# Router logits from attention sums and tokens, with the router weights folded into the output weights

## The diff under test

The logits of a token were formed from the normalised rows: 4 transposes for 256 rows (`x1t`), an eviction, then `lg` with `wgate` doubled. Now they are formed before the norm. The layer norm subtracts a mean and multiplies by one factor per row, so the order of the experts in a row follows from `(x + attn @ W_O) @ Wc`, with `Wc` the router weights less their column means; the factor is applied to the differences of the largest logits (`dlt`). `x @ Wc` comes out of the projection `kr` of the batch, in rows of its weights that were zero. `attn @ (W_O @ Wc)` uses the turned attention that `wo` uses, and the two are added in PSUM by a matmul with columns of the identity. `W_O @ Wc` is made once, in the first batch (`wt`, `wg`); the column means (`gm`) are made before the first projections. `kr_part` is held twice. The norm stands eight steps later, and `SCATTERS_FROM` goes from tile 10 to 8.

```diff
-PLAN = [dict(at=[0, 2, 10, 12], wo=[4, 8, 14, 16], ot=[6, 18]),
-        dict(x1t=[0, 2, 10, 12], lg=[4, 8, 16, 18], ot=[6, 14], x_t=[20, 22]),
+PLAN = [dict(at=[0, 2, 12, 14], wo=[8, 10, 22], lg=[4, 16, 20], ot=[6, 18]),
+        dict(wo=[0], lg=[2], ot=[6, 14], x_t=[20, 22]),
...
-RSTD_AT, NORM_AT, ROUTE_AT, EXP_AT, GATES_AT, POS_AT = 20, 22, 44, 46, 47, 56
+RSTD_AT, NORM_AT, ROUTE_AT, EXP_AT, GATES_AT, POS_AT = 27, 30, 44, 46, 47, 56
+WG_JOBS = {10: ("wt", 0), 14: ("wg", 0)}
-LAST_JOBS = {3 * PER_G + 16: ("at", 0), 3 * PER_G + 18: ("at", 1)}
+LAST_JOBS = {3 * PER_G + 16: ("at", 0), 3 * PER_G + 18: ("at", 1), 3 * PER_G + 20: ("lg", 0)}
...
-PROLOGUE = [("x_t", 0), ("x_t", 1), ("x_t", 2), ("x_t", 3), ("c_t", 0), ("kr", 0), ("c_t", 1), ("kr", 1),
+PROLOGUE = [("gm", 0), ("x_t", 0), ("x_t", 1), ("x_t", 2), ("x_t", 3), ("c_t", 0), ("kr", 0), ("c_t", 1), ("kr", 1),
...
-        ("tile", 0), ("ot", 7), ("norm", 0),
+        ("tile", 0), ("lg", 1), ("ot", 7), ("norm", 0),
         ("tile", 1), ("at", 2), ("at", 3),
-        ("tile", 2), ("wo", 2), ("wo", 3),
-        ("tile", 3), ("x1t", 0), ("x1t", 1), ("norm", 1),
-        ("tile", 4), ("lg", 0),
-        ("tile", 5), ("lg", 1), ("x1t", 2),
-        ("tile", 6), ("x1t", 3), ("route", 0),
-        ("tile", 7), ("lg", 2), ("rk", 0), ("gates", 0),
-        ("tile", 8), ("lg", 3), ("place", 0),
-        ("tile", 9), ("route", 1), ("send", 0),
-        ("tile", 10), ("rk", 1), ("gates", 1),
-        ("tile", 11), ("place", 1),
-        ("tile", 12), ("send", 1)]
-TAIL += [step for k in range(PLAN_STAGES) for step in (("tile", 13 + k), ("plan", k))]
+        ("tile", 2), ("route", 0), ("lg", 2), ("wo", 2),
+        ("tile", 3), ("wo", 3), ("rk", 0), ("gates", 0),
+        ("tile", 4), ("lg", 3), ("place", 0),
+        ("tile", 5), ("norm", 1), ("send", 0),
+        ("tile", 6), ("route", 1),
+        ("tile", 7), ("rk", 1), ("gates", 1),
+        ("tile", 8), ("place", 1),
+        ("tile", 9), ("send", 1)]
+TAIL += [step for k in range(PLAN_STAGES) for step in (("tile", 10 + k), ("plan", k))]
...
-SCATTERS_FROM = 10
+SCATTERS_FROM = 8
...
-                    elif kind == "x1t":
-                        pe.wait_ge(s_x1, b * 8 + 2 * n + 2)
+                    elif kind == "gm":
+                        pe.wait_ge(s_wkr, 16 * 2)
+                        pe.wait_ge(s_setup, 2)
                         for dt in range(DT):
-                            for t in range(2):
-                                mm = nc.tensor.transpose(misc[:, (dt * 2 + t) * P:(dt * 2 + t + 1) * P],
-                                                         z[:, b % 2, 2 * n + t, dt * P:(dt + 1) * P], ident[:])
+                            mm = nc.tensor.matmul(misc[:, 0:QUAD], ones[:], wgate[:, dt, :],
+                                                  start=dt == 0, stop=dt == DT - 1)
+                    elif kind == "wt":
+                        for nt in range(DT):
+                            for kt in range(DT):
+                                mm = nc.tensor.transpose(misc[:, (nt * DT + kt) * P:(nt * DT + kt + 1) * P],
+                                                         wo[:, kt, nt * P:(nt + 1) * P], ident[:])
+                    elif kind == "wg":
+                        pe.wait_ge(taken["gm"], 1)
+                        pe.wait_ge(taken["wt"], 1)
+                        for kt in range(DT):
+                            for nt in range(DT):
+                                mm = nc.tensor.matmul(misc[:, kt * QUAD:(kt + 1) * QUAD],
+                                                      wo_t[:, nt, kt * P:(kt + 1) * P], wgate[:, nt, :],
+                                                      start=nt == 0, stop=nt == DT - 1)
                     elif kind == "lg" and n % 2 == 0:
+                        pe.wait_ge(taken["at"], b * 4 + n + 2)
                         if b == 0:
-                            pe.wait_ge(s_setup, 6)
-                        pe.wait_ge(taken["x1t"], b * 4 + n + 2)
+                            pe.wait_ge(taken["wg"], 1)
                         for m in range(2):
                             for dt in range(DT):
                                 to = QUAD * (2 * m + dt)
-                                mm = nc.tensor.matmul(misc[to:to + QUAD, 0:2 * P], wgate[:, dt, :],
-                                                      attn_t[:, m, dt, :], start=True, stop=True)
+                                nc.tensor.matmul(misc[to:to + QUAD, 0:2 * P], wgo[:, dt, :],
+                                                 attn_t[:, m, dt, :], start=True, stop=dt > 0)
+                        for m in range(2):
+                            to, of = QUAD * 2 * m, QUAD * (n + m)
+                            mm = nc.tensor.matmul(misc[to:to + QUAD, 0:2 * P], ident[:, of:of + QUAD],
+                                                  kr_part[:, b % 2], start=False, stop=True)
...
                     if (kind, n) == ("kr", 0):
-                        pe.wait_ge(s_setup, 3)
+                        pe.wait_ge(s_setup, 5)
...
+                act.wait_ge(s_zero, 1)
+                act.dma_start(wgate[:, :, 0:E], wg.rearrange("(t p) n -> p t n", p=P)).then_inc(s_wkr, 16)
                 act.wait_ge(s_zero, 2)
                 act.dma_start(wkr[:, :, DH:DH + DR], w_kr.rearrange("(t p) n -> p t n", p=P)).then_inc(s_wkr, 16)
...
+                    elif kind == "gm":
+                        total_of = misc[:, 0:E].unsqueeze(1).to_broadcast([P, DT, E])
+                        nc.vector.scalar_tensor_tensor(wgate[:, :, 0:E], total_of, -1.0 / D, wgate[:, :, 0:E],
+                                                       ALU.mult, ALU.add).then_inc(taken[kind], 1)
+                        dve.wait_ge(taken[kind], 1)
+                        nc.vector.tensor_copy(wkr[:, :, 0:E], wgate[:, :, 0:E]).then_inc(s_setup, 1)
...
-                    nc.vector.tensor_tensor(dlt[:, ts], top[:, ts], top[:, ts, 0:1].to_broadcast(sh),
-                                            ALU.subtract).then_inc(s_dexp, 1)
+                    step(nc.vector.tensor_tensor(dlt[:, ts], top[:, ts], top[:, ts, 0:1].to_broadcast(sh), ALU.subtract))
+                    dve.wait_ge(s_rstd, part(b, h))
+                    nc.vector.scalar_tensor_tensor(dlt[:, ts], dlt[:, ts], 2.0, rstd[:, ts].to_broadcast(sh),
+                                                   ALU.mult, ALU.mult).then_inc(s_dexp, 1)
...
-                dve.wait_ge(s_wkr, 16)
+                dve.wait_ge(s_wkr, 16 * 2)
                 for to, of in ((0, 1), (1, 0)):
                     nc.vector.tensor_copy(wkr[:, :, DH + DR + to:QUAD:2],
                                           wkr[:, :, DH + of:DH + DR:2]).then_inc(s_setup, 1)
+                evac("gm", 0, 0, PROLOGUE)
```

More of the change, by code:

```diff
@@ L155 @@
 SCORES_AT, PROJ_RING_AT, HOLDER = score_ring()
-ACT_TAKES = ("x_t", "c_t", "v", "at", "x1t")
-LATE = ("at", "wo", "x1t", "lg", "rk")
+ACT_TAKES = ("x_t", "c_t", "v", "at", "wt")
+LATE = ("at", "wo", "lg", "rk")
 NEXT = ("x_t", "c_t", "kr", "v")
-JOBS = {"proj": 8, "ot": 8, "at": 4, "wo": 4, "x1t": 4, "lg": 4, "rk": 1, "x_t": 4, "c_t": 2,
+JOBS = {"proj": 8, "ot": 8, "at": 4, "wo": 4, "lg": 4, "rk": 1, "gm": 1, "wt": 1, "wg": 1, "x_t": 4, "c_t": 2,
         "kr": 3, "v": 4}
-PROLOGUE = [("x_t", 0), ("x_t", 1), ("x_t", 2), ("x_t", 3), ("c_t", 0), ("kr", 0), ("c_t", 1), ("kr", 1),
+PROLOGUE = [("gm", 0), ("x_t", 0), ("x_t", 1), ("x_t", 2), ("x_t", 3), ("c_t", 0), ("kr", 0), ("c_t", 1), ("kr", 1),
             ("proj", 0), ("kr", 2), ("proj", 1)]
@@ L167 @@
 TAIL = [("pv", 0), ("wo", 0), ("pv", 1), ("wo", 1), ("pv", 2), ("acc", 7),
-        ("tile", 0), ("ot", 7), ("norm", 0),
+        ("tile", 0), ("lg", 1), ("ot", 7), ("norm", 0),
         ("tile", 1), ("at", 2), ("at", 3),
-        ("tile", 2), ("wo", 2), ("wo", 3),
-        ("tile", 3), ("x1t", 0), ("x1t", 1), ("norm", 1),
-        ("tile", 4), ("lg", 0),
-        ("tile", 5), ("lg", 1), ("x1t", 2),
-        ("tile", 6), ("x1t", 3), ("route", 0),
-        ("tile", 7), ("lg", 2), ("rk", 0), ("gates", 0),
-        ("tile", 8), ("lg", 3), ("place", 0),
-        ("tile", 9), ("route", 1), ("send", 0),
-        ("tile", 10), ("rk", 1), ("gates", 1),
-        ("tile", 11), ("place", 1),
-        ("tile", 12), ("send", 1)]
-TAIL += [step for k in range(PLAN_STAGES) for step in (("tile", 13 + k), ("plan", k))]
-TAIL += [("tile", n) for n in range(13 + PLAN_STAGES, TAIL_TILES)]
-TAIL_ACC = (("at", 2), ("wo", 2), ("x1t", 0), ("lg", 0), ("x1t", 2), ("lg", 2), ("lg", 3))
-SCATTERS_FROM = 10
+        ("tile", 2), ("route", 0), ("lg", 2), ("wo", 2),
[7 more added lines that the diff above has]
+TAIL += [step for k in range(PLAN_STAGES) for step in (("tile", 10 + k), ("plan", k))]
+TAIL += [("tile", n) for n in range(10 + PLAN_STAGES, TAIL_TILES)]
+TAIL_ACC = (("ot", 7), ("at", 3), ("wo", 2), ("rk", 0), ("rk", 1))
+SCATTERS_FROM = 8
 def banks_before(sequence):
@@ L355, in layer @@
         latent = sb("latent", [P, S], where=A)
```

(47 more changed lines are left out.)

## The computation

```python
# 4 sequences of 1024 tokens, D = 256, 16 heads, all float32
attn = softmax(clip(Q @ K.T, -80, 80) / sqrt(24), causal) @ V      # latent projections, rope
x = layernorm(x + attn @ W_O)                                       # x1
logits = x @ Wg                                                     # 8 experts
probs, idx = top_k(softmax(logits), 2)
ffn = sum over the 2 experts of prob * (relu(x @ W1[e] + b1[e]) @ W2[e] + b2[e])
x = layernorm(x + ffn)
```

## Baseline

| | |
|---|---|
| time, median of 3 runs (lowest to highest) | 810.73 us (810.26 to 812.12) |
| profiled execution: time / span | 811.02 us / 809.3 us |
| busy: PE, DVE, ACT, POOL | 749.9, 503.5, 465.8, 280.1 us |
| chain that ended last: PE, DVE, ACT, issue | 80%, 8%, 5%, 4% of the span |
| mean granted PE clock | 0.984 |

### One profiled run, no edit

One profiled execution on the slowest core, in us unless ns is written; L12 is line 12 of the kernel. 1 busy time (PEld: TensorE's weight loads), 2 busy tenths in 40 slices (PEclk: granted clock), 3 DMA queues, 4 the chain that ended last, 5 costly groups with the idle time before them and its releaser, 6 DMA issues.

```text
span 809.3 us, 18837 instructions
## 1 busy us (share of the span) xinstructions
PE 749.9 (93%) x5787; PEld 432.1 (53%) x5787; DVE 503.5 (62%) x1502; ACT 465.8 (58%) x881; POOL 280.1 (35%) x444
## 2 busy tenths in 40 slices
PE   6898999999999999999999889999999999999960
PEld 3323333433333433333443223889999999999950
DVE  2565565787765687765777897556663333334656
ACT  2768658558668657757666666343434344343444
POOL 2132132041356141266131276123554222222444
PEclk9999999999999999999999999999999999999995
DMA  6002800001013000013000013956889877768826
GB/s 166 1 2 70 295 1 2 1 1 28 14 40 132 1 1 16 19 41 104 9 2 1 1 53 105 322 171 190 270 270 287 258 247 205 222 208 277 275 94 234
DMA packets 61761, 93.89 MB, mean 116 GB/s; under 512 B 10272, under 2 KB 32640, under 8 KB 61536
## 3 DMA queue, kind: packets, MB, share of 16 engines
q1 hardware_dynamic: 53792, 73.74, 30.3%
q0 software_dynamic: 6480, 17.83, 5.8%
q10 hardware_dynamic: 1392, 1.12, 0.5%
HBM read 69.45 MB, written 23.22 MB: 115 GB/s over the span
## 4 chain that ended last, share of the span: by engine, by line
PE 80%; DVE 8%; ACT 5%; issue 4%; POOL 1%; DMA 1%; DVEq 0%; SPq 0%; POOLq 0%; ACTq 0%
PE scores L733 17%; PE scores L819 15%; PE scores L831 15%; PE acc L753 13%; ACT p_sb L867 4%; PE scores L665 4%; PE misc L682 3%; DVE p_sb L1160 2%; PE misc L670 2%; PE misc L659 2%; PE scores L806 2%; PE misc L639 1%; DVE fst L1343 1%; PE misc L634 1%; DVE p_sb L1339 1%
## 5 line engine op out<-in xcount | busy, mean ns | idle before, releaser
L867 ACT ACTIVATE p_sb<-scores 128x1024 f32<-128x1024 f32 (+3 forms) x384 | 295.4, 816 | 141.4 <-PE scores L733 141.3
L1160 DVE TENSOR_SCALAR p_sb<-p_sb 128x1024 f32<-128x1024 f32 (+3 forms) x384 | 228.5, 609 | 100.2 <-ACT p_sb L867 97.0
L1412 POOL TENSOR_SCALAR_AFFINE_SELECT p_sb<-p_sb 128x256 f32<-128x256 f32 x256 | 111.9, 450 | 293.8 <-DVE p_sb L1160 293.5
L733 PE MATMUL scores<-heads 32*128 32x512 f32 (+3 forms) x1536 | 178.8, 534 | 22.2 <-ACT p_sb L867 19.1
L753 PE MATMUL acc<-p_sb,v_aug 128*17 128x512 f32 (+3 forms) x1536 | 161.9, 494 | 0.2 <-POOL p_sb L1412 0.2
L968 ACT ACTIVATE x_t<-scores,b_t 128x128 f32<-128x128 f32 x284 | 81.1, 368 | 104.2 <-PE scores L819 103.6
L831 PE MATMUL scores<-w_sb,x_t 128*128 x568 | 134.2, 380 | 0.0
L1458 POOL DMA_INDIRECT expert_out_scratch<-x_in,dest x71 | 69.4, 977 | 177.8 <-DVE dest L1321 110.8
L733 PEld LDWEIGHTS scores<-heads 32*128 32x128 f32 x1536 | 62.1, 183 | 102.0 <-ACT p_sb L867 66.5
L831 PEld LDWEIGHTS scores<-w_sb,x_t 128*128 128x128 f32 x568 | 102.6, 191 | 11.0
L1328 DVE TENSOR_TENSOR x_t<-scores,b_sb 128x256 f32<-128x256 f32 x71 | 30.1, 424 | 125.1 <-PE scores L831 121.4
(11 more groups left out here) (178 smaller groups left out, 707.5 us busy)
## 6 DMA issues: line engine op xcount, KB each, us to landing
w_sb<-in_L_ffn_W_dram SPq DMA_DIRECT2D x32, 512.0 KB, 5.1
heads<-in_L_ffn_W_dram SPq DMA_DIRECT2D x23, 512.0 KB, 5.0
v_aug<-in_L_ffn_W_dram SPq DMA_DIRECT2D x12, 512.0 KB, 4.1
z<-in_L_ffn_W_dram SPq DMA_DIRECT2D x12, 512.0 KB
kr<-expert_in_scratch SPq DMA_DIRECT2D x36, 130.0 KB, 2.9
latent<-expert_in_scratch SPq DMA_DIRECT2D x35, 130.0 KB, 3.0
p_sb<-expert_out_scratch SPq DMA_DIRECT2D x16, 256.0 KB, 3.9
out_dram<-p_sb SPq DMA_DIRECT2D x16, 256.0 KB
```

The costliest lines, as they stand in the source:

```text
L733: mm = nc.tensor.matmul(scores[:, SCORES_AT[b, u + j // 2] % S_SLOTS, j % 2, o:CHUNK], heads[rows, g % 2, 1, kt * P:(kt + 1) * P], heads[r ...
L867: nc.scalar.activation(p_sb[:, u % P_SLOTS, :, o:CHUNK], scores[:, SCORES_AT[b, u] % S_SLOTS, :, o:CHUNK], ACT.Exp, scale=SCALE).then_inc( ...
L1160: nc.vector.tensor_scalar(pp, pp, EXP_LO, EXP_HI, ALU.max, ALU.min).then_inc(s_clip, 1)
L1412: nc.gpsimd.affine_select(out=pp, in_=pp, compare_op=ALU.is_ge, fill=0.0, base=0, pattern=[[0, 2], [1, P]], channel_multiplier=-1).then_in ...
```

## Measured

The edit cost 1.4% of the run time.

| | before | after |
|---|---|---|
| time, median (lowest to highest) | 810.58 us (810.26 to 812.12, 4 runs) | 821.99 us (821.85 to 824.27, 4 runs) |
| ratio after / before | | 1.0137, 95% interval 1.0124 to 1.015 |
| profiled execution: time / span | 811.02 / 809.3 us | 824.27 / 822.5 us |
| busy PE, DVE, ACT, POOL | 749.9, 503.5, 465.8, 280.1 us | 751.3, 505.3, 459.1, 281.4 us |
| mean granted PE clock | 0.984 | 0.980 |

The kernel became 1.4% slower. The profiled execution of after is itself 2.3 us over its median, so the difference of the two traces, 13.2 us, is larger than that of the medians, 11.4 us.

What follows compares the result with a forecast made beforehand. The prediction took TensorE to bound the kernel where the change acts. It summed 810.7 - 10.2 - 1.5 - 1.5 + 4 + 1.5 + 2.7 = 805.7 and forecast 805.5 us, range 801.0 to 809.5.

Steps and rivals of the forecast that it cites:

- the folding: First batch: folding the weights once costs four transposes and eight short matmuls, about 1.5 us added.
- the start: Kernel start: column sums first in TensorE's order await weights, so it begins near 8.1 instead of 5.23 us; 2.7 us lost.
- what leaves its queue comes back nearly in full: Attention and expert tiles: removing all 64 transposes of normalised rows from TensorE saves 10.2 us.
- The wait of 2.3 us: Tail: TensorE's wait on the norm ahead of the transposes goes; 1.5 us of it counted as saved.
- The relief of ScalarE: ScalarE loses 16 evictions; TensorE waits for its exponentials here and there, so 1.5 us saved.
- The strongest way to the other side: Attention: freed TensorE time becomes waits; only the tail's 2 to 3 us return against 8 us new work, 814 us.
- the chance of slower: Whole kernel: slower was given 0.11, the same 0.12, faster 0.77.
- The tail was forecast as a gain: Tail: its removed transposes (1.2 us busy) and the wait on the norm were counted as time saved.
- The new logit matmuls: Eight logit jobs: two added 256-column matmuls in each, 0.5 us per job, 4 us added.

Runs made afterwards that it cites:

- the run with both edits: Changed kernel with side jobs moved from narrow into full-width pairs and the last batch's second-half norm one step earlier in the tail; 814.86 us, ratio 1.0047.

## Afterwards

### Why the prediction was wrong

The forecast was 805.5 us, in a range of 801.0 to 809.5; measured were 821.99 us, from 810.58 us.

**The main cause.** Most of the TensorE time that the change takes out of attention was slack, and what it adds stands where nothing hides it. The jobs that turned normalised rows kept TensorE busy for 2.6 us in each of three batches, but had lengthened the loop by only 1.2 us a batch, 0.8 us of it a wait for VectorE's norm. With these jobs left out of the kernel before, nothing added and the norm in its old place, the ratio was 0.9993 (0.9976 to 1.001): the wait came back ahead of the heads, and nothing measurable was won. In the changed kernel the norm stands later and that wait is not there, but its logit jobs and moved output-weight jobs used up what the removed jobs gave back: the first 44 units of a batch last 58.67 us, before 58.60 to 58.63 us. On top come, by the two traces, a later start (4.8 us in the profiled pair), the folding of the weights (0.7 us), a multiplication on VectorE for which ScalarE's router exponential waits (0.40 us in each of three batches), a logit job at the end of attention (1.2 us), and a stall of 4.0 us in the tail with a lower clock behind it (5.0 us for both). With the side jobs put into wide pairs and the norm in the tail made earlier, the kernel took 814.86 us, ratio 1.0047 against 1.0137. The multiplication was not tested alone, and the start only in part: with the column sums behind the first transposes the first scores came 3.4 us earlier than in the changed kernel, but a stretch of lower clock took 3.4 us back.

**The step that failed: that TensorE, busy for 49.42 of 50 us, bounds attention, so that what leaves its queue comes back nearly in full (10.2 us).** A busy share of 99% was taken for a bound. The 48 transposes that stood in attention were 7.8 us busy; with their waits they had lengthened the loop by 3.5 us, and 2.3 us of that were waits for the norm. In pairs of units of full width (scores for 512 queries), scores and exponentials take turns: 1.14 us, about 1.0 us, and 2.37 us from one pair to the next even where TensorE has nothing else to do and idles for 0.67 to 0.88 us. A turning job slid into that gap, and TensorE looked full. The first batch, which has no such jobs, showed the gap in the trace of before. The Trainium skill, Perfetto Trace Analysis, section Identifying the Most-Contended Engine, says that matmul busy time is no good measure of how near TensorE is to its peak and points to the busy share of the weight loads. The trace agrees on the first: TensorE was busy for 49.42 of 50 us where 2.6 us of turning jobs a batch had lengthened the loop by 1.2 us. Weight loads were busy for 17.88 of 50 us in that stretch of attention, and for 65.18 of 70 us in the expert tiles; that this share tells how much work a stretch can lose is not shown here. The same page, section Optimization Strategy, says that a gap which repeats on the engine that should be full can mean too few buffers. The repeated 0.67 to 0.88 us on the scores fit that, but no run here had more banks.

**A row was misread.** The prediction took VectorE and ScalarE to stay below TensorE where the last batch ends as well. There the row has VectorE busy for 43.18 us of 50 and TensorE for 42.89 us.

**The wait of 2.3 us was put in the wrong place.** It was read as a wait in the tail; it stood in attention, about 0.8 us at the first turning job of each of three batches. Leaving the jobs out alone removed it, and three waits of 0.9 us for the heads took its place, since VectorE's norms then held up the heads directly. In the changed kernel, whose norm stands eight steps later, neither wait shows.

**The relief of ScalarE (1.5 us) did not come.** TensorE's waits for exponentials rose from 19.1 to 26.4 us, because freed TensorE time turns into just this wait; 1.2 us of the rise come from the later router exponential.

**The strongest way to the other side was named, and under-weighted.** It said that freed time turns into waits and gave 814 us; the chance of slower was 0.11. The mechanism was right; the tail was not, for it took 2 to 3 us back from there.

**The tail was forecast as a gain, and became the largest loss.** The prediction counted its four turning jobs and did not follow the new order of steps, one tile apart. GpSimd's reciprocal root for the last norm came behind the output rows of tile 4, VectorE waited 3.16 us for it, and the expert choice was late for TensorE, which stood 4.0 us at the job that ranks rows within an expert. With this job moved one tile later the wait only changed to ScalarE (3.6 us, total 820.51 us). With the norm one step earlier TensorE's stall shrank to 1.6 us, and the expert stage gained no delay at all on the kernel before, as against 5.0 us. The total of that run, 820.75 us, does not settle it by itself; with the side jobs in wide pairs as well the ratio went from 1.0105 to 1.0047.

**The places of the moved jobs were not priced.** An output-weight job lengthened its pair by 1.93 us at unit 22, a narrow pair (2.05 to 3.98 us), and by 1.6 us at unit 16, a wide one (2.15 to 3.77 us); two logit jobs at units 34 and 36 cost 0.1 us together. Putting these jobs back into wide pairs was worth 0.73 us a batch.

**The added terms were sized fairly.** The new logit matmuls were busy for 4.9 us (4 forecast), the folding cost 0.7 us (1.5 forecast). The start cost 4.8 us in the profiled pair against 2.7 us; over five traces with the sums first the first scores came at 22.5 to 24.3 us, over two that start like the kernel before at 19.5 and 21.1 us, some 3 us apart on the mean. The profiled pair is the widest of these, since the first projection also ran slower in the changed kernel's trace, 3.02 instead of 1.88 us; in the other four with the sums first it took 1.88 to 2.18 us.

### What to carry to other kernels

Before counting on time freed on a busy engine, find a stretch of the same loop that lacks the work to be removed and look at its period: if the period is the same there, the work was free. A test that leaves work out holds for the order in which it ran: a wait can move behind the next step of the same late engine. Price a side job by the pair of steps it sits in, not by its own duration. When the steps of an in-order tail are moved closer together, follow for each step which engine's result it waits for and what that engine does first.

### What the runs showed of the hardware that was not expected

- The granted clock fell to 0.50 at the long stall of the tail: in the four traces in which TensorE stood 3.6 to 4.0 us there, it stayed low for 3.4 us in three and for 6.8 us in one. In the four with no stall there of more than 1.6 us it did not fall.
- It also fell without a long stall: for 10.3 us at 21.1 us in the run with the column sums behind the transposes, behind a wait of 1.69 us that the changed kernel had too without such a stretch, and for 3.4 us at 489 us in the trace of before (at the same step of the program, 496 us, in that of after). Ahead of that one TensorE was busy for 15.70 of 19.30 us (before; length, busy PE, PEld, DVE, ACT, POOL, then the clock):

```profile
470.00:489.30 19.30, 15.70 (x160) 4.97 (x156) 18.51 (x45) 14.00 (x22) 14.50 (x22) 1.00 0.12 43
489.30:492.72 3.42, 3.42 (x17) 0.33 (x10) 2.94 (x7) 2.82 (x3) 2.60 (x3) 0.50 0.31 113
```

- Such stretches come and go: the run with both edits had none until its final phase. Single times differ by a few us for this alone.
- The start of one and the same code varied: first scores at 19.50 and 21.12 us in the kernel before and in its copy without the turning jobs.
- Away from such stretches the traces repeat closely: units 0 to 47 of three batches took 63.72 or 63.73 us in the changed kernel, and 63.00 us each with its side jobs in wide pairs.
